# A graph network on one core: gathers and scatters without clears of a spare tile between them, one-hots compared in 16 bits, ranks from broadcast products

### What is the reference?

```python
edge_index = jnp.stack([src, dst])
h = jnp.maximum(_layernorm(x, axis=-1), 0.0)
x = x + gnn0(h, edge_index, ...)      # two rounds: relu((h + segment_sum(h[src], dst)) @ W1 + b1) @ W2 + b2
h = jnp.maximum(_layernorm(x, axis=-1), 0.0)
x = x + gnn1(h, edge_attr3_2x32, src, dst, ...)   # attention: softmax over the edges of each dst, 2 heads of 32
h = jnp.maximum(_layernorm(x, axis=-1), 0.0)
x = x + gnn2(h, edge_attr_2, weight, edge_index)  # 4 x 4 tent basis: sum_k basis_k * (x[src'] @ w[k]) summed by node
h = jnp.maximum(_layernorm(x, axis=-1), 0.0)
x = x + gnn3(h, edge_index, edge_attr_3, ...)     # three spline convolutions, 125 kernels, 8 corners per edge:
# z = einsum('ni,kio->nko', x, W); msg = einsum('es,eso->eo', basis, z[col * K + idx]); segment_sum(msg, row) / degree
return x
```

### What was edited?

The spare tile is gone in all six stages: no clear after an indirect DMA, and no wait for older clears before one. One-hots are compared between 16-bit operands: the node numbers of the edges are kept or first copied as bfloat16 (`lo_s`, `lo_d`, `lo_now`), the column numbers are a bfloat16 tile stored column by column and eight times each, and the one-hots come out as columns x tiles, so that TensorE and ScalarE read one tile's one-hot with a stride of eight elements. In tent and the last spline the column numbers are put into PSUM by eight transposes. In the last spline ScalarE widens the one-hots to float32, which VectorE wrote directly before. In the place phase the ranks of a group take 13 products whose moving operand is broadcast over tiles, and the total is read from a ninth slot of the same PSUM tile.

```diff
-class Spare:
-    WIDTH = 192
-    def __init__(self, k, ph):
-        self.of = sb(k, ph, "spare", [LO, T, self.WIDTH])
-        self.cleared, self.seen = ph.sems("cleared", "spared")
-    def begin(self, pool):
-        pool.sem_inc(self.cleared, T)
-    def again(self, pool, g, t):
-        if t % (T // 2) == 0:
-            pool.sem_inc(self.seen, 1)
-            pool.wait_ge(self.cleared, g * T + (t + T // 2))
-            pool.sem_inc(self.seen, 1)
-    def clear(self, pool, t):
-        pool.memset(self.of[:, t, :], 0.0).then_inc(self.cleared, 1)
...
-def one_hot(k, dve, out, lo, column=None):
-    return dve.tensor_tensor(out, mid(k.column[:] if column is None else column, T), last(lo, LO), ALU.is_equal)
+def columns(k, ph):
+    return sb(k, ph, "column16", [LO, LO, T], BF16)
+def fill_columns(k, dve, c, column16):
+    c.after(dve.tensor_copy(column16[:], last(k.column[:], T)))
+class PsumColumns:
+    def __init__(self, k, ph):
+        self.k = k
+        self.rows = sb(k, ph, "rows", [LO, T, LO], BF16)
+        self.of = pb(k, ph, "column16", [LO, LO, T], BF16)
+        self.rowed, self.columned = ph.sems("rowed", "columned")
+    def begin(self, dve):
+        for j in range(T):
+            m = dve.tensor_scalar(self.rows[:, j, :], self.k.ones16[:], self.k.eighth[:], float(j * (LO // T)), ALU.mult, ALU.add)
+        m.then_inc(self.rowed, 1)
+        dve.wait_ge(self.columned, 1)
+    def turn(self, pe):
+        flat = self.of[:].rearrange("p l t -> p (l t)")
+        pe.wait_ge(self.rowed, 1)
+        for j in range(T):
+            m = self.k.nc.tensor.transpose(flat[:, j * LO:(j + 1) * LO], self.rows[:, j, :], self.k.ident16[:])
+        m.then_inc(self.columned, 1)
+def one_hot(dve, out, column16, lo):
+    return dve.tensor_tensor(out, column16, mid(lo, LO), ALU.is_equal)
...
-        total_p = [pb(k, ph, f"total_p{b}", [LO, 512]) for b in range(2)]
...
-                        dve.tensor_tensor(s.run[:], s.run[:], total_p[b][:, 0:2 * KEYS], ALU.add)
+                        dve.tensor_tensor(s.run[:], s.run[:], rank_p[b][:, 1, 4 * 2 * KEYS:5 * 2 * KEYS], ALU.add)
...
-                        for t in range(T):
-                            to = rank_p[b][0:P, t // 4, (t % 4) * 2 * KEYS:(t % 4 + 1) * 2 * KEYS]
-                            nc.tensor.matmul(to, before16[:], one[:, t, :], start=True, stop=t == 0)
-                            for u in range(t):
-                                nc.tensor.matmul(to, k.ones16[:], one[:, u, :], start=False, stop=u == t - 1)
-                        for u in range(T):
-                            m = nc.tensor.matmul(total_p[b][:, 0:2 * KEYS], k.ones16[:], one[:, u, :],
-                                                 start=u == 0, stop=u == T - 1)
+                        def upon(half, first, count):
+                            at = rank_p[b][0:P, half, (first - 4 * half) * 2 * KEYS:(first - 4 * half + count) * 2 * KEYS]
+                            return at.rearrange("p (t h) -> p t h", t=count)
+                        nc.tensor.matmul(upon(0, 0, 4), before16[:], one[:, 0:4, :], start=True, stop=False)
+                        for u in range(3):
+                            nc.tensor.matmul(upon(0, u + 1, 3 - u), k.ones16[:], mid(one[:, u, :], 3 - u), start=False, stop=u == 2)
+                        nc.tensor.matmul(upon(1, 4, 5), k.ones16[:], mid(one[:, 0, :], 5), start=True, stop=False)
+                        nc.tensor.matmul(upon(1, 4, 4), before16[:], one[:, 4:8, :], start=False, stop=False)
+                        for u in range(1, T):
+                            first = max(4, u + 1)
+                            m = nc.tensor.matmul(upon(1, first, T + 1 - first), k.ones16[:], mid(one[:, u, :], T + 1 - first),
+                                                 start=False, stop=u == T - 1)
                         m.then_inc(ranked, 1)
...
                         for t in range(T):
-                            spare.again(pool, i * 2 + b, t)
                             scattered.pace(pool, i, b, t)
                             pool.indirect_dma_start(
                                 out=s_rows, out_offset=bass.IndirectOffsetOnAxis(ap=pos_i[b][:, t, 0:1], axis=0),
                                 in_=row_now[b][:, t, :], in_offset=None).then_inc(scattered.landing(b, t), 16)
-                            spare.clear(pool, t)
                 for b in range(2):
...
-        hot16 = [sb(k, ph, "hot16", [LO, T, LO], BF16) for _ in range(2)]
+        hot16 = [sb(k, ph, "hot16", [LO, LO, T], BF16) for _ in range(2)]
...
-                        one_hot(k, dve, hot16[b2][:], row[b][:, :, SLO], column_p).then_inc(hot, 1)
+                        c.after(dve.tensor_copy(k.lo_s[:, tiles(g)], row[b][:, :, SLO]))
+                        one_hot(dve, hot16[b2][:], column16[:], k.lo_s[:, tiles(g)]).then_inc(hot, 1)
...
-                            m = nc.tensor.transpose(turned_p[:, t, :], hot16[b2][:, t, :], k.ident16[:])
+                            m = nc.tensor.transpose(turned_p[:, t, :], hot16[b2][:, :, t], k.ident16[:])
...
-                        nc.scalar.copy(hot_s[b % 2][:], hot16[b % 2][:]).then_inc(widened, 1)
+                        nc.scalar.copy(hot_s[b % 2][:], hot16[b % 2][:].rearrange("p l t -> p t l")).then_inc(widened, 1)
                         act.wait_ge(loaded[b], i * 16 + 16)
                         act.sem_inc(seen, 1)
-                        nc.scalar.copy(k.head_s[:, tiles(g), SLO], row[b][:, :, SLO])
                         nc.scalar.copy(k.head_s[:, tiles(g), NODE], row[b][:].bitcast(I32)[:, :, DST])
...
-                        one_hot(k, dve, hot_d[b % 2][:], row[b][:, :, DLO]).then_inc(hot, 1)
+                        c.after(dve.tensor_copy(lo_now[b % 2][:], row[b][:, :, DLO]))
+                        one_hot(dve, hot_d[b % 2][:], column16[:], lo_now[b % 2][:]).then_inc(hot, 1)
...
-def gather(pool, to, table, indices, i, b, gathered, spare=None):
+def gather(pool, to, table, indices, i, b, gathered):
     for t in range(T):
         gathered.pace(pool, i, b, t)
-        if spare is not None:
-            spare.again(pool, i * len(to) + b, t)
         pool.indirect_dma_start(out=to[b][:, t, :], out_offset=None, in_=table,
                                 in_offset=bass.IndirectOffsetOnAxis(ap=indices.now[b][:, t:t + 1], axis=0)).then_inc(gathered.landing(b, t), 16)
-        if spare is not None:
-            spare.clear(pool, t)
...
-                    one_hot(k, dve, hot_d[b2][:], k.lo_d[:, tiles(g)]).then_inc(hot, 1)
+                    one_hot(dve, hot_d[b2][:], column16[:], k.lo_d[:, tiles(g)]).then_inc(hot, 1)
...
-                        one_hot(k, dve, hot16[b2][:], k.head_s[:, tiles(g), SLO], column_p).then_inc(hot, 1)
+                        one_hot(dve, hot16[b2][:], column.of[:], k.lo_s[:, tiles(g)]).then_inc(hot, 1)
...
+        hot16 = [sb(k, ph, "hot16", [LO, LO, T], BF16) for _ in range(2)]
...
-                        one_hot(k, dve, hot_s[b2][:], k.head_s[:, tiles(g), SLO], column_p).then_inc(hot, 1)
+                        one_hot(dve, hot16[b2][:], column.of[:], k.lo_s[:, tiles(g)]).then_inc(hot, 1)
...
+                        act.wait_ge(hot, g + 1)
+                        nc.scalar.copy(hot_s[b % 2][:], hot16[b % 2][:].rearrange("p l t -> p t l")).then_inc(widened, 1)
...
-                        pe.wait_ge(hot, g + 1)
+                        pe.wait_ge(widened, g + 1)
...
-                        one_hot(k, dve, hot_d[(b + 2) % 8][:], k.lo_d[:, tiles(g + 2)]).then_inc(hot, 1)
+                        one_hot(dve, hot_d[(b + 2) % 8][:], column16[:], k.lo_d[:, tiles(g + 2)]).then_inc(hot, 1)
...
-        k.lo_d = sb(k, None, "lo_d", [LO, (G + 2) * T])
+        k.lo_d = sb(k, None, "lo_d", [LO, (G + 2) * T], BF16)
+        k.lo_s = sb(k, None, "lo_s", [LO, (G + 2) * T], BF16)
```

More of the change, by code:

```diff
@@ L233, in constants_phase @@
     k.lane = sb(k, None, "lane", [LO, 1])
+    k.eighth = sb(k, None, "eighth", [LO, 1])
     k.ident = sb(k, None, "ident", [LO, LO])
@@ L274, in _ @@
                 dve.wait_ge(made, 3)
-                dve.tensor_copy(k.lane[:], lane_i[:])
+                c.after(dve.tensor_copy(k.lane[:], lane_i[:]))
+                c.after(dve.tensor_scalar(lane_i[:], lane_i[:], 3, None, ALU.logical_shift_right))
+                dve.tensor_copy(k.eighth[:], lane_i[:])
                 c.after(dve.tensor_copy(k.column[:], col_i[:]))
@@ L535, in place_phase @@
         scattered = Landings(ph, "scattered", 2)
-        spare = Spare(k, ph)
         def at(x, b):
@@ L636, in _ @@
             def _(pool):
-                spare.begin(pool)
                 with pool.Fori(0, pairs) as i:
@@ L771, in turn_phase @@
         held_p = pb(k, ph, "held_p", [LO, 512])
-        pair, column_p = held_p[:, 0:T * 25].rearrange("p (t x) -> p t x", t=T), held_p[:, 256:256 + LO]
+        pair = held_p[:, 0:T * 25].rearrange("p (t x) -> p t x", t=T)
+        column16 = columns(k, ph)
         sp_ = Spline(k, ph)
```

(50 more changed lines are left out.)

2 lines of the change are left out of this document (removed).

### What did one profiled run look like?

How to read it: one execution, slowest core, us unless ns; L and a number is a source line. 1 busy time by engine, 2 the same in 40 slices (tenths; PEclk the granted TensorE clock), 3 DMA queues, 4 the chain that set the end, 5 groups by cost and what they waited for, 6 DMA issues and landing times. The chain is left out here.

```text
span 10372.6 us, 152846 instructions
## 1 busy us (share of the span) xinstructions
PE 5565.9 (54%) x36304; PEld 4649.1 (45%) x36433; DVE 6788.9 (65%) x16516; ACT 2942.8 (28%) x7350; POOL 7124.9 (69%) x10729
## 2 busy tenths in 40 slices
PE   4333255554666665767674666666544444753333
PEld 3333244443544443455553666666434444433332
DVE  6555477775522222688887888888567777656666
ACT  0000022221144442122222777777421111410000
POOL 3888788885088885688884555555158888058887
PEclk8555556555577775666665555555565555865555
DMA  6332222221666764233334999999332223888887
GB/s 205 124 123 78 63 67 70 69 68 54 184 247 249 252 247 119 66 82 85 82 82 136 351 352 353 355 352 351 113 98 50 48 47 45 321 288 236 236 236 207
DMA packets 894626, 1760.55 MB, mean 170 GB/s; under 512 B 486978, under 2 KB 487287, under 8 KB 889896
## 3 DMA queue, kind: packets, MB, share of 16 engines
q0 software_dynamic: 317952, 1023.05, 31.5%
q1 hardware_dynamic: 537384, 598.27, 17.3%
q10 hardware_dynamic: 39168, 138.04, 3.4%
HBM read 1150.36 MB, written 611.50 MB: 170 GB/s over the span
## 5 line engine op out<-in xcount | busy, mean ns | idle before, releaser
L1694 POOL DMA_INDIRECT got<-corners,now x1664 | 1700.9, 1022 | 1399.7 <-DVE now L1682 645.3
L1694 POOL DMA_INDIRECT got<-node_rows,now x1664 | 1683.1, 1011 | 733.1 <-issue 666.4
L146 POOL MEMSET spare<- 128x192 f32 x4944 | 1377.0, 279 | 2.7
L1694 POOL DMA_INDIRECT got<-patches,now x832 | 810.5, 974 | 442.1 <-DVE now L1682 281.2
L2464 PE MATMUL sum_p<-msg_s,hot_s 128*128 128x64 f32 x3328 | 734.2, 422 | 509.3 <-DVE msg_s L1942 509.3
L2464 PEld LDWEIGHTS sum_p<-msg_s,hot_s 128*128 128x128 f32 x3328 | 717.7, 332 | 515.2 <-issue 515.2
L893 POOL DMA_INDIRECT d_rows<-row x832 | 820.5, 986 | 184.1 <-issue 150.5
L647 POOL DMA_INDIRECT s_rows<-row_now,pos_i x784 | 758.3, 967 | 158.2 <-issue 129.6
L2020 PE MATMUL acc_p<-msg,hot_s 128*128 128x32 f32 x1664 | 376.2, 402 | 797.7 <-DVE msg L1950 797.7
L2020 PEld LDWEIGHTS acc_p<-msg,hot_s 128*128 128x128 f32 x1664 | 362.7, 330 | 812.0 <-issue 812.0
L1739 DVE TENSOR_TENSOR a<-a,sum_p 128x64 f32 x832 | 183.9, 221 | 822.4 <-issue 357.5
(11 more groups left out here) (417 smaller groups left out, 14281.7 us busy)
## 6 DMA issues: line engine op xcount, KB each, us to landing
corners<-z SPq DMA_DIRECT2D x245, 960.0 KB
corners<-z SPq DMA_DIRECT2D x98, 864.0 KB
d_rows<-empty ACTq DMA_DIRECT2D x32, 1586.0 KB
row<-d_rows SPq DMA_DIRECT2D x104, 488.0 KB
corners<-z SPq DMA_DIRECT2D x49, 672.0 KB
s_rows<-empty ACTq DMA_DIRECT2D x32, 962.0 KB
row<-s_rows SPq DMA_DIRECT2D x104, 296.0 KB
got<-node_rows,now POOLq DMA_INDIRECT x1664
```

Of the source, the lines that this page charges most:

```text
L146: pool.memset(self.of[:, t, :], 0.0).then_inc(self.cleared, 1)
L1694: pool.indirect_dma_start(out=to[b][:, t, :], out_offset=None, in_=table, in_offset=bass.IndirectOffsetOnAxis(ap=indices.now[b][:, t:t + 1 ...
```

### How long did it take before?

| stage, about when (us) | stretch read | POOL busy | DVE busy | PE busy | DMA share | indirect DMAs | us per group |
|---|---|---|---|---|---|---|---|
| place, 195 to 1290 | 400:600 | 176.5 | 105.0 | 66.8 | 0.36 | 143 | 11.2 |
| turn, 1310 to 2500 | 1600:1800 | 176.8 | 143.3 | 102.3 | 0.25 | 142 | 11.3 |
| second sum, 2870 to 4060 | 3200:3400 | 176.4 | 56.8 | 131.4 | 0.68 | 140 | 11.4 |
| score, 4200 to 5520 | 4800:5000 | 162.7 | 172.2 | 139.6 | 0.32 | 126 | 12.7 |
| messages, 5630 to 7350, no clears | 6000:6200 | 105.1 | 167.2 | 129.4 | 0.93 | 96 | 16.7 |
| tent, 7600 to 8810 | 8000:8200 | 173.0 | 156.0 | 101.0 | 0.22 | 140 | 11.4 |
| last spline, 9170 to 10340 | 9400:9600 | 176.7 | 130.3 | 64.3 | 0.80 | 145 | 11.0 |

### What did the forecast say?

GpSimd's issue of indirect DMAs was taken to bound five of the six stages with clears, VectorE score. 477 us (four stages) + 62 (score) + 73 (tent) = 612 us, so 10376 - 612 = 9764 us, range 9640 to 9920 us.

### Did it help?

New time over old: 0.9413, so faster.

The changed kernel took 9767.19 us (median of four runs, 9763.27 to 9769.94), against 10375.37 us for the kernel before on the same chip. The ratio is 0.9413, with a 95% interval of 0.9397 to 0.943. The profiled execution's span is 9761.4 us; that of before is 10372.6 us.

A forecast was written before the change was run, and what follows sets the result against it.

The forecast's parts named there:

- GpSimd's cadence: GpSimd's issue of indirect DMAs bounds five of six stages with clears, busy 173 to 177 us of every 200; score excepted.
- a clear is worth about 0.145 us and not its 0.28 us: Between indirect DMAs: without the clear the cadence falls from 1.39 to 1.24 us, as the gap grows to 0.30 us.
- The term of those stages: Clears gone: 114 us in place, 121 us each in turn, second sum and last spline, 477 us together.
- The DMA share of last spline: Last spline: the share would rise from 0.80 to 0.90, below the 0.93 that the message stages sustain.
- Score: the term: Score, where VectorE is busy 172 us of 200: shorter one-hots save 0.6 us x 104 = 62 us.
- Tent: Tent: GpSimd's limit falls 1.16 us a group, VectorE soon becomes the limit; 0.7 us x 104 = 73 us saved.
- the middle between nothing and all: Score's one-hot of 1.24 us on VectorE: between 0 and 1.24 us can go, taken as 0.6 us.
- no share in stages that GpSimd bounds: One-hots outside score and tent are off the path, so shortening them was given no saving.
- The prediction's way to a slower kernel: 16-bit comparisons and strided one-hots slow indirect DMAs and weight loads over 0.15 us each; near 10450 us; chance of slower 0.03.
- Ranks by 13 products: Place: the shorter products are hidden behind GpSimd, so no saving was counted for them.

### Why was the prediction right in the total, and which two terms were off?

**The main cause: GpSimd's cadence.** In place, turn, second sum and last spline GpSimd issues one indirect DMA after the other without a break, and each stage lasts as long as that series. Taking the clears out and nothing else brought the kernel from 10374.88 to 9935.06 us, 440 of the 608 us; in its trace those four stages are 413 us shorter and tent 40 us. The prediction said so, and also that a clear is worth about 0.145 us and not its 0.28 us. That holds: without clears the gap between two indirect DMAs grows from 0.16 to 0.30 us. The changed kernel with clears of 8 columns, 0.12 us each instead of 0.28 us, and with their waits shows why: it took 9794.46 us, only 27 us more than without any, at a cadence of 1.26 us against 1.25 us. In these stages GpSimd lets 0.30 us pass between two indirect DMAs even with nothing between them, and a clear that fits inside it is almost free. The 192-column clear ran past it: 0.28 us and another 0.16 us before the next indirect DMA.

**The term of those stages was some 13% too large.** Forecast were 477 us for the four stages, measured 423 us. The step that was off is the price of 0.145 us a clear, taken from two cadences with two decimals, one of last spline and one of a message stage, and used for all four. Worked out from each stage's own time it was 0.134 us in place, 0.126 us in turn, 0.120 us in second sum and 0.136 us in last spline. The median time from one indirect DMA to the next fell by 0.142, 0.135, 0.141 and 0.139 us in them, which is 456 us together; the other 33 us are longer gaps than the median's, 18 of them in second sum. There, without clears, GpSimd runs up against landings that it had not waited for, as its waits in 1000 us of that stage show, before (3000:4000) and after (2700:3700):

```profile
POOL got L1694 <- DMA got<-node_rows,now: 3.2, 20, 0.2
```

```profile
POOL got L1706 <- DMA got<-node_rows,now: 57.4, 68, 2.2
```

68 of these are at most 0.30 us of ordinary gap each, 20 us in all, so about 37 us are real waits for rows still on their way, up to 2.2 us long. Counting all idle time before its gathers in this stretch, 276.4 us for 762 of them, GpSimd lost 48 us beyond 0.30 us each. The gathers themselves were shorter than before, 951 ns against 996 ns, which gave 34 us of that back:

```profile
L1706 POOL DMA_INDIRECT got<-node_rows,now x762 | 724.8, 951 | 276.4 <-issue 219.0 <-DMA got<-node_rows,now 57.4
```

The DMA share of last spline, which was expected to reach 0.90, rose from 0.80 to 0.84 (9200:9400), and stayed below the 0.93 of the message stages.

**Score: the term missed a second cause of the same size.** Forecast were 62 us, from one-hots of half the length; measured 110 us. The one-hot went from 1.25 to 0.69 us, 0.55 us x 104 = 57 us, as forecast. The rest was not in the prediction at all: in each of the 13 passes of score's loop VectorE stood still for about 3.55 and 1.96 us at its top while 8 KB pieces of its instructions were fetched again, five a pass, three of them at the top. The change moves the loop by 20 instructions, and the fetches and stalls are gone. Moving it by 30 instructions in the old kernel, with all else as it was, shortened score from 1308.5 to 1252.6 us and the kernel from 10374.88 to 10308.64 us. The two parts add up to nearly all of it: 56 us for the place, and 52 us from there to the 1200.2 us that score takes with 16-bit one-hots and clears. The clears had no part in it: with the clears taken out of the old kernel and nothing else, score took 1308.3 us.

The Trainium skill, Runtime: NRT & Kernel Launch, section Instruction fetch mechanics, says that a taken branch to code outside the instruction memory's window forces a DMA fetch of the target before execution goes on. The stall of 3.55 us between the last instruction of one pass and the first of the next, with three fetches in that and the following stall, agrees with it. The same section gives refills of 16 KiB; the fetches here carried 0.32 MB in 39 packets, 8 KB each, and that measurement decides for this queue.

**Tent: right, by two halves.** Forecast were 73 us, with GpSimd and VectorE near each other; measured 78 us, from 1199.2 to 1121.1 us. Taking out the clears alone gave 40 us (1159.0), the changed kernel with its clears put back kept 36 us (1163.5), both together gave 78 us.

**Sixteen-bit one-hots: the middle between nothing and all was taken, 0.6 us, and it was 0.55 us.** The Trainium skill, VectorE: DVE Perf Modes, section What auto-detection actually checks, says that the engine takes a double-rate mode when every tensor is 16-bit with a step of one. Here 1234 ns became 692 ns, 1.8 times the rate, which agrees with it. The prediction gave them no share in stages that GpSimd bounds; in second sum they gave 21 us all the same (1195.2 to 1173.8 us with the clears kept), as gathers beside a one-hot took 1.19 us before and 1.05 us with them. In turn the changed kernel with its clears put back was 9 us slower than before (1184.3 to 1193.4 us). The prediction's way to a slower kernel, 16-bit and strided one-hots that slow each indirect DMA and weight load by more than 0.15 us, did not come: the indirect DMAs slowed most in those scatters, from 986 to 998 ns, and the weight loads of the second sum's one-hots went from 121 to 169 ns.

**Ranks by 13 products: nothing, as forecast.** Place took 1000.5 us with 44 products a group and no clears, and 1000.0 us with 13.

**Why the total came out so close.** The four stages gave 54 us less than forecast, and score, tent and messages 57 us more (48 + 5 + 4), so the stages together gave 615 us where 612 were forecast; the whole span got 611 us shorter. The two misses cancel. The agreement of 9764 and 9767 us is in part luck, and the forecast of score lacked one of its two causes.

### What carries over to other kernels?

Before pricing an instruction of an engine that bounds a stage, find in the trace a stretch where the same neighbours follow each other without it: the difference of the two cadences is its price, and here it was half the instruction's duration. When a loop shows idle time "issue" of microseconds once a pass, look for instruction fetches in the DMA queues of that stretch. Here the place of one loop in the program cost 0.6% of the kernel, and two different edits ahead of it took that away, so look for such a shift before you credit a gain to what the change is about.

### What did the runs show of the hardware that was not expected?

- Indirect gathers took longer beside a large VectorE instruction: in 480 us of second sum those beside a float32 one-hot took 1.19 us on average, up to 1.98 us, the others 0.95 us. With the 16-bit one-hot it was 1.05 us, up to 1.46 us. Why they do was not tried.
- Reading a one-hot with a step of eight 16-bit elements costs ScalarE twice the time: its widening copy of 1024 elements went from 1048 ns to 2011 ns. TensorE's load of such a one-hot as weights went from 121 to 169 ns in second sum. No run separates what either cost the kernel.

Groups of ScalarE in tent, before and after:

```profile
L1889 ACT CAST hot_s<-hot 128x1024 f32<-128x1024 bf16 x104 | 109.0, 1048 | 0.0
```

```profile
L1898 ACT CAST hot_s<-hot 128x1024 f32<-128x1024 bf16 x104 | 209.1, 2011 | 0.0
```

- A 16-bit one-hot with one operand in PSUM is as quick as with both in SBUF: 691 ns in tent, 681 ns in the last spline, 692 ns in score.
- What window of instructions VectorE holds, and at which places a loop of 335 instructions has to be fetched again, stays open: only three places were run, one with fetches and two (20 and 30 places later) without.
